# Queries and keys produced already turned, and the next half's tokens moved to the head of the half step

### Which function is being tuned?

```python
h = tokens(x) @ W.T + b                                # 4096 tokens, 768 -> 192
h = h + attn0(layernorm(h))                            # causal softmax attention, rotary by head number
h = h + ffn0(layernorm(h))                             # softmax attention, bias, 2 of 8 low-rank experts on q, k, v
h = h + attn1(layernorm(h))                            # linear attention: local, strided and anchored bands
h = h + ffn1(layernorm(h))                             # one of 3 experts per pair of images, 192 -> 768 -> 192

def attn0(x):
    q, k, v = split(x @ w_qkv)                         # per head
    q, k = rotary(q), rotary(k)
    return softmax(mask(q @ k.T / 4)) @ v @ w_o

def ffn0(x):
    qkv = x @ W_qkv.T + b_qkv
    gate = top2(softmax(x @ W_gate.T + b_gate))
    qkv = qkv + sum(gate[n] * (x @ A[n].T) @ B_lora[n].T * 2)
    return softmax(q @ k.T / 4) @ v @ W_proj.T + b_proj
```

### Which lines change?

Queries and keys of both softmax attentions are computed with the weights as the stationary operand, so features lie on the partitions and tokens in the columns. The four heads 8 to 11 stand twice in the query and key weights, so there are 16 heads' columns in place of 12 (`QK` is 512); a copy of the keys by ScalarE, scaled by a column of zeros and ones, keeps one head of each pair in each of three sets. The turning through `turn_heads` and its copies are gone for these two attentions; the linear attention keeps them. The biases of queries and keys are added by ScalarE in that copy. The low-rank term is added with the same turned layout, and the turned down rows lie in the bank of values and gate. The token product of `new` goes to the head of the half step, into bank 1 in place of bank 2 for even tiles, and the order of parts changes on every engine. `band_products` waits until the tokens of `new` have been added.

```diff
+QK_HEADS = tuple(range(8)) + (8, 9, 10, 11) * 2
+QK = 2 * len(QK_HEADS) * HD
+KEY_SETS = 3
...
-            return own_bank(t, 2 + t % 2, D)
+            return own_bank(t, 1 + t % 2 * 2, D)
...
-        def turned_down_bank(p):
-            return at_bank(4 * (1 - p) + 1, 2 * TILE)
+        def turned_down_bank(t):
+            return v_bank(t, D + GATE + TILE)[:, D + GATE:]
...
+            def features_of(dst, weights, half, chunks):
+                both = slice(half.p * 2 * TILE, (half.p + 1) * 2 * TILE)
+                for m, c in enumerate(chunks):
+                    for n, (x_c, w_c) in enumerate(TERMS):
+                        mm = pe.matmul(dst[:, m * 2 * TILE:(m + 1) * 2 * TILE], weights[:, w_c, c * 128:(c + 1) * 128],
+                                       ln_t[:, x_c, both], start=(m == 0 and n == 0), stop=(n == len(TERMS) - 1),
+                                       skip_group_check=True)
+                return mm
...
-                products(first_qk_bank(t), tok(t), qkv_w[0], slice(0, 2 * D))
...
+            def first_keys(half):
+                pe.wait_ge(LN[0].copied, half.at(2, 2))
+                features_of(first_keys_bank(half.p), qkv_w[0], half, (2, 3)).then_inc(AT[0].keys, 2)
...
-            def turn_heads(s, half, u):
-                pe.wait_ge(s.copied, half.at(2, 2 if s is AT[0] else u + 1))
-                turn_all_heads(heads_banks(half.tiles[u]), half.tiles[u]).then_inc(s.turned, 1)
...
-                pe.matmul(qk_bank(t), down_t[:, t, :], lora_up[:, 0:2 * D], start=False, stop=True, skip_group_check=True)
...
+            def add_features(dst, half, chunks):
+                pe.wait_ge(RT.turned_copied, half.at(2, 2))
+                for m, c in enumerate(chunks):
+                    mm = pe.matmul(dst[:, m * 2 * TILE:(m + 1) * 2 * TILE].rearrange("p (t n) -> p t n", t=2),
+                                   lora_up[:, c * 128:(c + 1) * 128], down_t[:, half.pair, :], start=False, stop=True,
+                                   skip_group_check=True)
+                return mm
...
             def band_products(half, u):
                 pe.wait_ge(LN[2].copied, half.at(2, u + 1))
+                if half.has_latter:
+                    pe.wait_ge(embedded, half.at(2, 6))
...
             # TensorE's slot
                 scores(AT[0], now)
+                tokens(new, 0)
+                tokens(new, 1)
                 turn_normed(LN[2], old, 0)
                 turn_normed(LN[2], old, 1)
+                turn_weights(AT[0], now, 0)
                 band_products(old, 0)
                 band_products(old, 1)
-                keys_values(old)
-                turn_weights(AT[0], now, 0)
-                turn_second_features(old)
                 turn_weights(AT[0], now, 1)
                 weigh_values(AT[0], now, 0)
-                scores_by_head(old)
                 weigh_values(AT[0], now, 1)
                 project(0, now, 0)
+                keys_values(old)
                 project(0, now, 1)
+                turn_second_features(old)
+                scores_by_head(old)
+                turn_normed(LN[1], now, 0)
+                turn_normed(LN[1], now, 1)
+                route(now, 0)
+                route(now, 1)
                 anchors(old)
                 local(old)
                 global_states(old)
+                base_keys(now)
                 anchored_strided(old)
-                turn_normed(LN[1], now, 0)
-                turn_normed(LN[1], now, 1)
-                route(now, 0)
-                base_qk(now, 0)
-                route(now, 1)
-                tokens(new, 0)
-                tokens(new, 1)
+                base_queries(now)
                 turn_down(now)
-                base_qk(now, 1)
-                add_experts(now, 0)
-                add_experts(now, 1)
+                add_queries(now)
+                add_keys(now)
+                add_values(now, 0)
+                add_values(now, 1)
+                scores(AT[1], now)
                 turn_bands(old)
-                turn_heads(AT[1], now, 0)
-                turn_heads(AT[1], now, 1)
-                project_bands(old)
-                scores(AT[1], now)
                 turn_normed(LN[0], new, 0)
                 turn_normed(LN[0], new, 1)
-                first_products(new, 0)
-                first_products(new, 1)
-                turn_heads(AT[0], new, 0)
+                project_bands(old)
+                first_values(new, 0)
+                first_keys(new)
+                first_queries(new)
                 turn_weights(AT[1], now, 0)
-                turn_heads(AT[0], new, 1)
                 turn_weights(AT[1], now, 1)
+                first_values(new, 1)
                 weigh_values(AT[1], now, 0)
                 weigh_values(AT[1], now, 1)
+                image_means(old)
                 project(1, now, 0)
                 project(1, now, 1)
-                image_means(old)
...
             # ScalarE
-            def copy_heads(s, half, u):
-                act.activation(qk_t[t].rearrange("p (s g) n -> p s (g n)", s=2),
-                               heads_banks(t).rearrange("p (s n) -> p s n", s=2)[:, :, 0:NHG * TILE],
-                               ACT.Copy).then_inc(s.q_copied, 1)
+            def copy_keys(k, half):
+                act.wait_ge(AT[k].keys, half.at(2, 2))
+                src = (first_keys_bank, keys_bank)[k](half.p)
+                for n in range(KEY_SETS):
+                    op = act.activation(keys[half.p][:, n * 2 * TILE:(n + 1) * 2 * TILE],
+                                        src[:, n // 2 * 2 * TILE:(n // 2 + 1) * 2 * TILE], ACT.Identity,
+                                        bias=key_bias[k][n], scale=key_sets[n])
+                op.then_inc(AT[k].q_copied, 2)
...
             # VectorE's slot, its head
                 add(LN[2], old)
+                shift(AT[0], now, 0)
                 normalise(LN[2], old)
+                shift(AT[0], now, 1)
+                sums(AT[0], now, 0)
                 low(LN[2], old, 0)
                 low(LN[2], old, 1)
-                shift(AT[0], now, 0)
-                shift(AT[0], now, 1)
-                sums(AT[0], now, 0)
+                add(LN[0], new)
+                sums(AT[0], now, 1)
+                normalise(LN[0], new)
```

More of the change, by code:

```diff
@@ L66 @@
 C_MEAN = C_HALFNEG + 1
-C_END = C_MEAN + 2
+C_KEYS = C_MEAN + 2
+C_BIAS = C_KEYS + KEY_SETS
+C_ZERO = C_BIAS + 2 + KEY_SETS
+C_END = C_ZERO + 1
 E_B1 = 0
@@ L155, in build @@
         image_mean = cst[:, C_MEAN:C_MEAN + 2]
+        key_sets = [cst[:, C_KEYS + n:C_KEYS + n + 1] for n in range(KEY_SETS)]
+        zero = cst[:, C_ZERO:C_ZERO + 1]
+        query_bias = [None, [cst[:, C_BIAS + n:C_BIAS + n + 1] for n in range(2)]]
+        key_bias = [[zero] * KEY_SETS, [cst[:, C_BIAS + 2 + n:C_BIAS + 3 + n] for n in range(KEY_SETS)]]
         half_neg = cst[:, C_HALFNEG:C_HALFNEG + 1]
@@ L219, in build @@
                         .rearrange("p (t n m) -> p t n m", t=2, n=8) for p in range(2)] for n in range(2))
+        queries, keys = [by_half[:, p, 0:512] for p in range(2)], [by_half[:, p, 512:1280] for p in range(2)]
         qk_t = [x.rearrange("p (c n) -> p c n", c=6) for x in of_tile(0, 768)]
@@ L256, in build @@
         earlier = extra[0:BATCH, E_EARLIER:E_END]
[L259 to L263, removed]
+        raw_at = [0, 2 * (QK + D), 4 * (QK + D), 4 * (QK + D) + 6 * D]
+        qkv_raw = [arena[:, at:end].rearrange("p (c n) -> p c n", c=2) for at, end in zip(raw_at, raw_at[1:])]
+        GATE_AT = raw_at[3]
         gate_raw = arena[:, GATE_AT:GATE_AT + 2 * GATE].rearrange("p (c n) -> p c n", c=2)
         ANC_AT = GATE_AT + 2 * GATE
+        w1_raw = w1[:, 2:4, :].bitcast(F32)
         anc_km = arena[:, ANC_AT:ANC_AT + NHG * AROWS].rearrange("p (g n) -> p g n", g=NHG)
@@ L381, in build @@
         IM = sems("im_", "stats aggr eps rstd full mm copied")
-        AT = [sems(f"at{i}_", "qkv copied laid turned q_copied scores max shifted exp sums inv normed "
+        AT = [sems(f"at{i}_", "queries keys values copied laid q_copied scores max shifted exp sums inv normed "
                               "probs_turned probs_copied av") for i in range(2)]
@@ L518, in tokens @@
                 if half.has_former:
-                    pe.wait_ge(LA.parts, half.at(2, -2))
+                    pe.wait_ge(OUT[1].added, half.at(2, -2))
                 for k in range(KIN):
@@ L553, in first_products @@
                     pe.wait_ge(OUT[2].added, half.at(2, -2))
-                products(first_v_bank(t), tok(t), qkv_w[0], slice(2 * D, 3 * D)).then_inc(AT[0].qkv, 1)
-            def turn_heads(s, half, u):
-                if not half.exists:
-                    return
-                pe.wait_ge(s.copied, half.at(2, 2 if s is AT[0] else u + 1))
-                turn_all_heads(heads_banks(half.tiles[u]), half.tiles[u]).then_inc(s.turned, 1)
```

(43 more changed lines are left out.)

166 lines of the change are left out of this document (91 added, 75 removed).

### Where does the old version spend its time?

The page is one execution under the profiler, slowest core; times in us unless marked ns, Lnnn a source line. Parts: engine busy times, 40 slices in busy tenths (PEclk is TensorE's granted clock), DMA queues, the critical chain, the costliest instruction groups (busy, mean ns, idle before and its releaser), DMA issues.

```text
span 1139.6 us, 38357 instructions
## 1 busy us (share of the span) xinstructions
PE 942.2 (83%) x15373; PEld 845.2 (74%) x15374; DVE 709.8 (62%) x2267; ACT 471.0 (41%) x1041; POOL 213.7 (19%) x270
## 2 busy tenths in 40 slices
PE   2478988889898989898989888888888663899996
PEld 1467877778787868686878777878777552899996
DVE  4456666666676666666757575766666433566663
ACT  3234344443435353535253534344444220555552
POOL 1102111111111111202020202111111100233332
PEclk8699899898989898989898989889898775899999
DMA  9010002000201020002001000200020000111110
GB/s 361 16 64 10 22 3 78 3 22 3 78 2 22 2 78 2 22 9 72 16 9 61 20 16 10 76 4 22 3 72 3 14 3 14 36 45 42 42 39 22
DMA packets 35246, 41.06 MB, mean 36 GB/s; under 512 B 22112, under 2 KB 31744, under 8 KB 33696
## 3 DMA queue, kind: packets, MB, share of 16 engines
q1 hardware_dynamic: 32992, 35.62, 10.3%
q0 software_dynamic: 2112, 3.25, 1.2%
HBM read 26.12 MB, written 6.44 MB: 29 GB/s over the span
## 4 chain that ended last, share of the span: by engine, by line
PE 63%; DVE 19%; ACT 7%; issue 4%; POOL 3%; DMA 1%; SPq 1%; DVEq 0%; POOLq 0%; ACTq 0%
PE ps L497 11%; PE ps L910 5%; PE ps L521 5%; PE ps L882 5%; PE ps L505 4%; PE ps L590 4%; DVE arena L1298 3%; PE ps L540 3%; DVE row_max L1296 3%; POOL arena L1179 2%; PE ps L750 2%; PE ps L603 2%; PE ps L578 2%; ACT arena L957 2%; ACT arena L973 2%
## 5 line engine op out<-in xcount | busy, mean ns | idle before, releaser
L497 PE MATMUL ps<-qkv_w,ln_t 128*128 128x384 f32 (+2 forms) x960 | 186.1, 352 | 4.2 <-ACT ln_t L941 4.0
L497 PEld LDWEIGHTS ps<-qkv_w,ln_t 128*128 128x128 f32 x960 | 172.2, 219 | 14.0 <-ACT ln_t L941 14.0
L1179 POOL TENSOR_TENSOR arena<-arena,row_inv 128x768 f32<-128x768 f32 x64 | 93.1, 1475 | 208.2 <-DVE row_inv L1310 208.2
L505 PE MATMUL ps<-cst,qk 128*128 128x128 f32 x576 | 83.1, 281 | 47.4 <-ACT ln L950 27.1
L1170 POOL TENSOR_TENSOR tile_rstd<-tile_var_eps,cst 128x2 f32<-128x2 f32 x48 | 33.1, 690 | 432.3 <-DVE tile_var_eps L1261 432.3
L505 PEld LDWEIGHTS ps<-cst,qk 128*128 128x128 f32 x576 | 63.3, 142 | 55.5 <-ACT ln L950 29.9
L941 ACT ACTIVATE ln_t<-ps 128x384 fp32r<-128x384 f32 x96 | 45.3, 490 | 103.7 <-PE ps L540 101.2
L540 PE MATMUL ps<-cst,spare 128*128 128x128 f32 x288 | 59.0, 348 | 33.7 <-DVE spare L1284 33.7
L1296 DVE TENSOR_REDUCE row_max<-ps 128x12 f32<-128x768 f32 x64 | 60.9, 952 | 25.1 <-PE ps L578 25.1
L590 PE MATMUL ps<-cst,arena 128*128 128x128 f32 x384 | 57.7, 290 | 21.3 <-POOL arena L1179 20.1
L521 PE MATMUL ps<-tok_w,x_t 128*128 128x192 f32 x384 | 66.8, 332 | 9.0 <-DMA tok_b<-in_tok_b 9.0
(11 more groups left out here) (214 smaller groups left out, 1890.0 us busy)
## 6 DMA issues: line engine op xcount, KB each, us to landing
x_t<-in_x SPq DMA_DIRECT2D x8, 1536.0 KB, 6.7
vals<-ln SPq DMA_DIRECT2D x128, 48.0 KB, 2.0
arena<-resid SPq DMA_DIRECT2D x66, 48.0 KB, 2.0
out_h<-arena POOLq DMA_DIRECT2D x66, 48.0 KB, 1.8
resid<-h SPq DMA_DIRECT2D x32, 96.0 KB, 3.3
arena<-in_w SPq DMA_DIRECT2D x1, 2304.0 KB, 13.8
arena<-in_qkv_w SPq DMA_DIRECT2D x3, 576.0 KB, 8.9
w<-in_w SPq DMA_DIRECT2D x1, 1728.0 KB, 10.8
```

The lines of the kernel that those rows point to most:

```text
L497: mm = pe.matmul(dst, ln_t[:, x_c, act_cols], w[:, w_c, w_cols], start=(n == 0), stop=(n == len(TERMS) - 1), skip_group_check=True)
L505: mm = pe.transpose(dst[:, s * BANK + g * TILE:][:, 0:TILE], qk[:, t, 4 * c:4 * c + 4, :].rearrange("p a b -> p (a b)"), ident)
L1179: pool.tensor_tensor(weights, weights, row_inv[:, t, :].unsqueeze(2).to_broadcast([128, HEADS, SEQ]), ALU.mult).then_inc(s.normed, 1)
```

### How fast was the old version?

| | |
|---|---|
| median of 3 runs | 1141.56 us |
| lowest and highest | 1137.46 and 1142.84 us |
| the profiled execution's own time | 1141.21 us |
| its span | 1139.6 us |
| mean granted TensorE clock | 0.892 |
| TensorE busy | 942.2 us (83%) |
| VectorE busy | 709.8 us (62%) |
| ScalarE busy | 471.0 us (41%) |
| GpSimd busy | 213.7 us (19%) |
| chain that ended last | TensorE 63%, VectorE 19%, ScalarE 7% |

### What was expected?

TensorE, busy 88% of the 16 half steps, was taken as the bound. From 1141.6 us, 43 us of work and 19 us of waits were subtracted, with nothing for the clock: about 1080 us, range 1045 to 1118.

### Faster or slower?

New time over old: 0.9917, so faster.

| | before | after |
|---|---|---|
| median | 1141.07 us (6 runs) | 1130.70 us (6 runs, 1128.31 to 1135.35) |
| ratio to before | | 0.9917, 95% interval 0.9890 to 0.9943 |
| the profiled execution's own time, and its span | 1141.21 us, 1139.6 us | 1128.31 us, 1126.6 us |
| granted TensorE clock, whole span | 0.892 | 0.938 |
| TensorE busy | 942.2 us (83%) | 900.4 us (80%) |

The kernel became faster, by 0.8%, where 61 us (5.4%) had been forecast. The share of TensorE in the chain fell and that of VectorE and GpSimd rose.

A forecast was written before the change was run, and what follows sets the result against it.

The forecast's parts named there:

- Twenty products of 256 columns for ten of 384 and twelve transposes save 3.0 us in two attentions, and the low-rank term costs 0.3 us: net 2.7 us.: TensorE's work in both softmax attentions: 7.1 us each becomes 5.6 us; net 2.7 us a half step, 43 us in 16.
- No gain from the clock, since the tiny matmuls stay.: At least 4.6 us of a half step run at a granted 0.50; no gain counted there, as 69 tiny matmuls stay.
- Both round trips' waits go, 3.0 us, and 1.8 us are given back for VectorE's queue at the head: 1.2 us gained.: TensorE's waits for ScalarE's copy (1.8 us) and heads' copy (1.2 us) go; net 1.2 us a half, 19 us in all.
- the statement that VectorE is off the bound: In the half steps, VectorE loses the 128x384 addition but does not bound; TensorE, busy 88% of the time, does.
- Each part saves by itself, and the parts add up: Over 16 half steps, savings in work (43 us) and waits (19 us) are both subtracted from 1141.6, giving about 1080 us.
- The way to the other side: VectorE's head queue idles TensorE 3 us more a half step, slow clock costs 2 us: near 1178 us; slower, chance 0.07.

The follow-up runs named there:

- both reorderings: Changed kernel with VectorE's layer-norm low parts ahead of the first row sums, 1137.57 us; changed kernel with the whole head reordered on VectorE, ScalarE and TensorE, 1130.26 us.

### Why was the prediction wrong?

The kernel became faster, as forecast; the time, 1080 us with a range of 1045 to 1118, was missed by 51 us. The main cause is that less work on TensorE did not by itself make the kernel shorter: at the head of every half step (the main part has 16, of two 128-token tiles each) it now waits for one long queue on VectorE (two maxima, two subtractions, a row sum and the low parts of a layer norm), and what was taken off TensorE elsewhere turned for the most part into waits. The run that shows it: with the first softmax's maxima taken over 4 keys in place of 64, which takes 1.5 us a half step off VectorE and nothing off TensorE, the changed kernel went from 1130.7 to 1095.5 us, over three times what the whole change had gained. With the same work in another order on VectorE, ScalarE and TensorE at the head it took 1130.3 us. Whether the kernel before would have gained as much from the shorter maxima was not run.

The steps of the prediction, one by one, for a half step:

- *Twenty products of 256 columns for ten of 384 and twelve transposes save 3.0 us in two attentions, and the low-rank term costs 0.3 us: net 2.7 us.* Mis-sized, and right in the total busy time only by accident. The 256-column products do average 287 ns, near the 280 ns assumed. But the durations of matmuls overlap, so a count times a mean is not TensorE's time: six transposes of 279 ns each took 0.87 us together, not 1.67, and twenty 256-column products took 2.58 us, not 5.7. The low-rank term was miscounted too: on queries and keys it was four instructions of 384 columns a half step, not two, and became eight of 256 columns, not four. In the timelines at full clock, from one group's start to the next, products and transposes of the first attention took 4.7 us before and 3.9 us after; the second attention's, with the half at the slow clock priced as the other half, 3.3 and 2.8 us; the low-rank term 1.3 and 1.8 us. That is 0.8 us saved, not 2.7. The Trainium skill, TensorE: Matmul & The Clock Gate, section "Part 2: What happens when you issue a matmul", says that the drain of one matmul overlaps the next and that the spacing, not the latency, is the cost in a stream; the trace agrees, 2.58 us for twenty against a mean of 287 ns.
- *No gain from the clock, since the tiny matmuls stay.* Failed, in the kernel's favour. The granted clock in a half step rose from 0.91 to 0.97. The missing share of the clock is 4.9 us before (9% of 54.65) and 1.6 us after (3% of 53.68), so up to 3.3 us come back; busy time fell by 2.67 us, and less the 0.8 us of work 1.9 us are left for the clock, as a remainder and not by a run of its own. Neither half of the change had that clock: with the new layout in the old order it was 0.88, and with the new order on the old layout 0.91, as before; only the two together had 0.97.
- *Both round trips' waits go, 3.0 us, and 1.8 us are given back for VectorE's queue at the head: 1.2 us gained.* This is the step that failed most, 2.9 us a half step or 46 us in 16, and with it the statement that VectorE is off the bound. The two waits went, but 1.70 us more of idle time stand in the half step, not 1.2 us less. At the head alone 2.9 us were given back; with the new order on the old layout 2.9 and 2.2 us stood there in turn, so they come with the order. New waits that had not been counted are 0.9 us at the second scores for the masked copies of the keys, 1.0 us for the copy of the bands, 0.9 us for the copy of the heads in the linear attention, 0.8 us for the low parts of the layer norm between the two softmax attentions and 0.5 us for the turned down rows, 4.1 us in all. On the other side waits of the linear attention went that had not been counted either: 1.2 us for its copy of the values, and 0.6 and 0.5 us for its states and anchors. That the head transposes and the tokens in the middle had been filler for such waits is a reading of these numbers and not shown wait by wait.
- *Each part saves by itself, and the parts add up*, as the sum implied. Failed. The new layout in the old order took 1178.2 us, 37 us more than before. The new order with the old layout took 1264.6 us, though part of that came from how the two were joined. Together they take 1130.7 us. The likely reason, argued and not separated, is that the order opens room that only the layout, with no round trip ahead of the second scores, can use.
- *The way to the other side*, more idle time at the head with the clock falling behind it, was the right mechanism: 2.9 us of wait, and the twenty products of the linear attention (the band products) behind it at 4.67 in place of 3.1 us in the half step measured, at 3.9 us on average over twelve. It was given as the way to a slower kernel, with 7%; at the head it did happen, and it took most of the gain rather than all of it, as other waits went and the clock came back elsewhere in the half step.

The sum as measured, a half step: 0.8 us of work and some 1.9 us of clock saved, 1.7 us of waits added, 1.0 us net, 15.5 us in 16. By this sum the half step would have become 0.9 us longer but for the clock, for which the prediction had counted nothing: that the direction came out right was luck. The spans differ by 13.0 us and the medians by 10.4 us; the few us between were not traced to a place. The setup also has wider weights.

Whether the half step would be bound by TensorE with VectorE's queue shorter still was not tried. With the maxima shortened, TensorE still waited 1.4 us at the head.

### What carries over to other kernels?

Before pricing work taken off the busiest engine, look at what that work was covering: a transposition that stands between a request and its answer is worth nothing if the answer does not come sooner, and here the layout without the transposes, put in with the old order, made the kernel 37 us slower. Price matmuls from start to start in a timeline, never by count times mean. When a wait is named, list what else stands behind it in the releaser's queue; if the next answers come close behind, expect another order to move the gap, as both reorderings tried here did (1137.6 and 1130.3 us), and look for less work on the releasing engine, which here closed part of it (1095.5 us).

### What did the runs show of the hardware?

VectorE's subtractions of two SBUF operands were held up where GpSimd divided at the same time: four of them took 1.98 us beside a division and 0.75 us once moved clear of it, in otherwise the same kernel. Transfers do not explain it: at 420.46 us the four took 1.98 us again, with a DMA share of 0.00. Two 128x192 normalisations from SBUF took 1.82 us beside the next division and 0.67 us away from one. The 768-column row sum, with one operand, took 0.94 us away from a division (473.04) and, in another half step, 0.90 us beside one (512.16). The slow ones look held until the division ends and not slowed in proportion: one of the subtractions alone took 1.50 us beside a division of 1.53 us, and an operation on 128x2 elements that takes 0.17 us elsewhere took 0.91 us, to 515.26, beside divisions that ended at 515.23. The Trainium skill, GPSIMD Engine Reference, section "1. Specifications", names the SBUF interfaces as shared with VectorE, with contention for VectorE instructions with two SBUF inputs; the trace agrees for the subtractions, which have two, and for the row sum, which has one.

The length of a wait did not decide alone whether the granted clock fell behind it. In the changed kernel the same two waits, 1.9 and 1.1 us, were followed by twenty band products at 3.2 us in five half steps and at 3.9 to 4.7 us in seven. In the kernel before, the clock stayed at 1.00 behind a wait of 1.80 us (to 464.34) and was 0.50 from 473.31 to 475.58, behind one of 1.15 us. With waits of 0.4 and 1.1 us at the head the band products took 3.2 us in all twelve half steps, and the clock was 1.00 from 171 to 741 us.
